# A language-model tower on one core: probabilities times values placed behind the first-pass scores in two of eleven units

## The diff under test

In the slots with `k` = 2 and `k` = 3, `pv` comes after the first-pass unit of the slot and no longer between the second-pass unit and the first-pass unit. No instruction is added or taken away, and the other engines' programs stay as they are.

```diff
                 for t in range(A2):
                     g, k = t // N2, t % N2
                     pass2_unit(s, g, k)
+                    if not last or t + LEAD < A1:
+                        pass1_unit(*ahead(s, t))
                     if k in (2, 3) and not (first and g == 0):
                         pv(s if g else b, (g - 1) % G, k)
-                    if not last or t + LEAD < A1:
-                        pass1_unit(*ahead(s, t))
                     if k == 6:
                         pv(s, g, 0)
                     if k == 10:
                         pv(s, g, 1)
```

## The program it belongs to

```python
h = one_hot(x, 8000) @ L0_tok_weight                       # embedding, (8, 512, 256)
# attention, on _layernorm(h)
Q, K, V = to_heads(split(layernorm(h) @ W_qkv.T))
Q, K = apply_rope(Q), apply_rope(K)
scores = where(causal, Q @ K.T / sqrt(16), -inf)
h = h + (softmax(scores) @ V) @ W_o.T
# experts, on z = _layernorm(h)
chosen = argmax(z @ gate_w.T)
h = h + z + (z @ expert_w[chosen].T)
```

## Baseline

| | |
|---|---|
| time, median of 3 runs | 605.09 us (605.03 to 606.36) |
| the profiled execution | 602.25 us, span 600.5 us |
| mean granted TensorE clock | 0.970 |
| busy: PE, PEld | 518.4 us (86%), 291.7 us (49%) |
| busy: DVE | 431.1 us (72%) |
| busy: ACT, POOL | 289.1 us (48%), 327.9 us (55%) |
| chain that ended last, by engine | PE 51%; DVE 20%; issue 10%; ACT 6%; POOL 5%; DMA 4% |
| windows 130 to 462 us: PE busy in each stretch of 54 or 56 us | 51.50, 53.23, 53.51, 52.15, 53.81, 54.08 us |
| the same windows: DVE busy | 43.80, 46.67, 47.32, 43.95, 45.47, 43.68 us |

### Profiler output for the unedited kernel

The page is one execution under the profiler, slowest core; times in us unless marked ns, Lnnn a source line. Parts: engine busy times, 40 slices in busy tenths (PEclk is TensorE's granted clock), DMA queues, the critical chain, the costliest instruction groups (busy, mean ns, idle before and its releaser), DMA issues.

```text
span 600.5 us, 11981 instructions
## 1 busy us (share of the span) xinstructions
PE 518.4 (86%) x3680; PEld 291.7 (49%) x3680; DVE 431.1 (72%) x1174; ACT 289.1 (48%) x553; POOL 327.9 (55%) x534
## 2 busy tenths in 40 slices
PE   0637979799999999999999999999999997799782
PEld 0323435345554555455545554555456554387561
DVE  3487767678987897789778977797768878466121
ACT  0030565447554755575456545654566555532220
POOL 4600488348645864686468646725672523547663
PEclk9987989899999999999999999999999999999797
DMA  4035233103321232133213321332133246468880
GB/s 135 18 101 156 109 85 90 36 16 83 88 75 56 80 91 72 58 80 91 81 46 84 92 81 46 84 83 95 28 88 82 90 71 91 146 194 277 270 258 9
DMA packets 47901, 57.33 MB, mean 95 GB/s; under 512 B 8786, under 2 KB 38641, under 8 KB 47705
## 3 DMA queue, kind: packets, MB, share of 16 engines
q1 hardware_dynamic: 40238, 41.08, 25.7%
q0 software_dynamic: 6016, 14.05, 6.3%
q10 hardware_dynamic: 1584, 1.44, 0.8%
HBM read 18.76 MB, written 16.07 MB: 58 GB/s over the span
## 4 chain that ended last, share of the span: by engine, by line
PE 51%; DVE 20%; issue 10%; ACT 6%; POOL 5%; DMA 4%; SPq 1%; ACTq 1%; POOLq 0%; DVEq 0%
PE ps L1046 10%; PE ps L1140 9%; PE ps L1121 8%; DVE negm L731 7%; PE ps L1103 7%; PE ps L1379 4%; PE ps L1054 4%; ACT probs L562 4%; PE ps L1037 3%; POOL qk L419 2%; PE ps L1151 2%; PE ps L1106 2%; DVE xr L702 2%; DVE qk L724 2%; SPq L289 1%
## 5 line engine op out<-in xcount | busy, mean ns | idle before, releaser
L731 DVE TENSOR_REDUCE negm<-ps 128x1 f32<-128x384 f32 (+3 forms) x352 | 218.7, 638 | 78.6 <-PE ps L1106 73.8
L562 ACT ACTIVATE probs<-ps 128x512 f32<-128x512 f32 (+1 forms) x352 | 190.3, 558 | 133.6 <-PE ps L1121 107.3
L433 POOL TENSOR_SCALAR_AFFINE_SELECT probs<-probs 128x128 f32<-128x128 f32 (+2 forms) x352 | 119.6, 349 | 203.6 <-ACT probs L562 196.4
L1121 PE MATMUL ps<-qs,ks 99*128 99x256 bf16 (+3 forms) x512 | 128.9, 303 | 10.8 <-ACT probs L562 10.6
L1103 PE MATMUL ps<-ks,qs 96*128 96x384 bf16 (+3 forms) x512 | 134.2, 307 | 2.8 <-DVE negm L731 2.5
L1140 PE MATMUL ps<-probs,vbuf 128*32 128x512 f32 (+3 forms) x1024 | 96.8, 451 | 4.0 <-POOL probs L433 4.0
L1121 PEld LDWEIGHTS ps<-qs,ks 99*128 99x128 bf16 x512 | 46.3, 99 | 76.9 <-ACT probs L562 37.0
L1106 PE MATMUL ps<-causal,idb 128*128 128x128 bf16 x384 | 82.7, 223 | 0.0
L1046 PE MATMUL ps<-xnT,wqk 128*128 128x512 f32 x128 | 69.1, 632 | 3.0 <-DVE qk L724 2.3
L1103 PEld LDWEIGHTS ps<-ks,qs 96*128 96x128 bf16 x512 | 47.8, 98 | 43.4 <-DVE negm L731 20.0
L518 ACT ACTIVATE xnT<-ps 128x256 f32<-128x256 f32 (+1 forms) x56 | 24.8, 444 | 77.6 <-PE ps L1366 43.5
(11 more groups left out here) (105 smaller groups left out, 649.3 us busy)
## 6 DMA issues: line engine op xcount, KB each, us to landing
qs<-parts SPq DMA_DIRECT2D x186, 64.0 KB
ks<-parts SPq DMA_DIRECT2D x176, 64.0 KB
qs<-routed_rows SPq DMA_DIRECT2D x20, 258.0 KB, 3.5
ks<-routed_rows SPq DMA_DIRECT2D x20, 258.0 KB, 3.8
routed_rows<-pad SPq DMA_DIRECT2D x9, 258.0 KB, 7.1
we<-in_w_exp SPq DMA_DIRECT2D x1, 2048.0 KB, 9.1
ks<-parts ACTq DMA_DIRECT2D x16, 64.0 KB
wqk<-in_w_qk SPq DMA_DIRECT2D x1, 512.0 KB, 3.7
```

The costliest lines, as they stand in the source:

```text
L433: nc.gpsimd.affine_select(out=v, in_=v, compare_op=ALU.is_ge, fill=zero, base=0, pattern=[[0, U2[k][2]], [1, P]], channel_multiplier=-1).t ...
L562: nc.scalar.activation(probs[:, n % RING, 0:w], ps[:, S2B + n % 2, 0:w], ACT.Exp, scale=HEAD_DIM ** -0.5).then_inc(exped.sem, 1)
L731: nc.vector.tensor_reduce(negm[:, g % 2, h0:h0 + n, i], ps[:, S1B + at % 3, 0:n * (i + 1) * P].rearrange("p (h w) -> p h w", h=n), AX.X, A ...
L1121: mm = pe.matmul(ps[:, S2B + at % 2, x_ * w:(x_ + 1) * w], ks[s.parity][:, hd, j * P:(j + 1) * P], qs[s.parity][:, hd, j * P:S], start=Tru ...
```

## On the chip

Run time went down by 0.6%.

With 20 runs of each, the kernel with the change takes 603.65 us (median, 598.16 to 607.13) and the kernel before 606.78 us (604.8 to 611.69). The ratio of the runs is 0.994, with a 95% interval of 0.9916 to 0.9964: faster by 0.6%, or by 2.2 to 5.1 us (the two medians alone are 3.1 us or 0.5% apart). The kernel before has a higher median here than the 605.09 us of the three runs ahead of the prediction, which are three of the 20.

The account below looks back on a forecast made before the run. The prediction took TensorE as the bound, busy for 94 to 97% between 130 and 462 us. Its terms, -0.5 + 0.5 us, summed to no change, 605.1 us, with a range of 603.0 to 607.5 us.

Parts of the forecast that it names:

- first-pass scores come up to 0.57 us earlier: In the changed slots, first-pass scores and VectorE come earlier, but VectorE isn't the bound: a gain of 0 to 1 us.
- the direct cost of the order: On TensorE in the changed slots, one entry and one exit of the values' matmuls remain at the same price: about nil.
- the later release of the probabilities' buffers: At a sequence's start buffers come free about 0.3 us later; may show once or twice in the last sequence, 0.3 us each.
- the way to slower: First-pass weight loads' hidden waits exposed, 0.35 us in about half of some 30 slots: 5 us, 610 us; slower's chance 0.18.

## Review

### Why the prediction was wrong

The prediction was no change, 605.1 us, with a chance of 0.16 for a gain of over 0.3%, which is what came. The kernel became 0.6% faster by the ratio of the runs, 603.65 us against 606.78 us by the medians. That 603.65 us lies in the range of 603.0 to 607.5 is luck. The range was laid around 605.1 us, and in 20 runs the kernel before took 1.7 us more than that.

**The main cause.** First-pass scores in two of a sequence's 44 slots reach VectorE earlier, and two later waits of TensorE go. With the new order in those two slots alone (14 and 24; 16 of the 60 places of the change) the time was 0.9926 of before; with it in the other 44 places, 1.0023, within the noise. From slot 14 it goes by VectorE's split of the maxima, two GpSimd operations of 2.1 us and ScalarE's middle part, behind which stand the exponentials that the second-pass unit of slot 21 needs: -0.46 us in each of six sequences, and -0.43 us with slot 14 changed alone. From slot 24 it goes by VectorE, which doesn't wait for TensorE again until the layer norm that the transposes of slot 34 need: -0.48 to -0.96 us in each of five sequences. Of that, 0.30 us in each is idle time closed. The rest is small VectorE operations that took less time where they now fall, and it isn't slot 24's own: with the two slots alone it was missing in two sequences, and slot 14 alone brought it in one. Both paths were also shortened from the other end, with TensorE's order unchanged. ScalarE's middle part two slots later gave -0.64 us at slot 21, and a piece of the other norm moved behind the awaited one gave -0.49 to -0.79 us before slot 35. That GpSimd hands on what VectorE wins is read from the timeline, where both of its operations start 0.76 us earlier; no run isolates it. What the other 44 places brought was 0.28 us once, and 0.5 us at one slot of the last sequence, a wait for VectorE's division.

**The step that failed.** The prediction said that first-pass scores come up to 0.57 us earlier "and VectorE with them; but it isn't the bound", and gave this 0 to 1 us. The steps at full clock sum to 6.3 us (2.8 and 3.5). VectorE was 82% busy over these stretches, and that average hid that after the maximum of slot 24 it ran for 10 us without a wait for TensorE, up to the layer norm that TensorE waited for. So the 0.31 us that it was idle just before came back to TensorE. The prediction also counted only what first-pass units wait for maxima themselves (0.6 us). The price of late maxima was paid elsewhere: between 120 and 480 us TensorE waited 6.1 us for exponentials and 2.8 us for the layer norm, which now are 3.6 and 0. And the page of before had GpSimd waiting 6.0 us for the split maxima (the low part, line 424; 3.2 us now); the prediction never followed that wait to the engines behind it.

**Nearly right: the direct cost of the order.** The prediction took one entry and one exit of the values' matmuls as before, at the same price, and so nil. But where they now stand ahead of a float32 matmul, the slot is 0.04 to 0.05 us longer (slot 25 of sequence 4 took 1.92 us instead of 1.87 us; slot 14, which has such a matmul behind it in the last sequence alone, loses its 0.04 us there alone). With five such slots a sequence that is 1.2 us in all.

**Right: the later release of the probabilities' buffers.** The prediction had ScalarE wait longer for it, hidden but for 0.3 us once or twice in the last sequence. ScalarE waited 24.3 us for it instead of 21.9 us, 14 times in each, and the second-pass units near a sequence's start came at most 0.05 us later in sequences 1 to 6. In the last sequence slots 2 and 4 were 0.28 and 0.24 us longer, close to the forecast, and slot 6 gave it back; with the new order everywhere but in slots 14 and 24 it was the same.

**Not seen: the way to slower.** The prediction feared that weight loads' 33 hidden waits for maxima, 11.5 us, would become visible. They became 20 waits and 7.2 us. The number of places was 60, not up to 59.

**What the clock does to the comparison.** At full clock the steps leave 4.7 us in sequences 1 to 6, after the small losses and a new wait in one sequence for keys that hadn't landed, and 0.8 us in the last, 5.5 us together. The 20 runs of each show less, 3.1 us between the medians and 2.2 to 5.1 us by the ratio. The runs don't say whether the difference is the clock: over 20 runs the mean granted clock was 0.9586 with the change, over 19 runs of before on another occasion 0.9605, but 0.9571 with the new order in the 44 places other than slots 14 and 24, which is no faster at all. Runs at one clock are the better measure. Twelve runs of before at 0.957 to 0.959 took 609.8 us (median), and seven with the order changed in the two slots alone at 0.955 to 0.959, on the same chip, 604.05 us: 5.8 us less, for steps that sum to 6.2 us with the last sequence.

### What to carry to other kernels

Don't ask whether the fed engine bounds the kernel on average; look for the stretch in which it has its last idle time before somebody waits for it, because an idle piece closed ahead of such a stretch can come back in full, as 0.30 us did in each of five sequences here. What comes on top, as 0.31 to 0.53 us did here, may be a matter of where small operations fall: look whether it comes in every repeat and in every variant before counting on it. Follow an operation that moves through every engine behind it, in the order in which each in-order engine works: here 0.45 us on TensorE came back seven slots later by way of four engines. And where only a few of many moved places pay, keep only those: by the traces the two slots alone kept all of the net gain and had none of the small losses in sequences 1 to 6, though the times don't tell that kernel from the whole change.

### What the runs showed of the hardware

**A long GpSimd operation holds up a short VectorE one until it ends.** A VectorE cast of 128x16 elements takes 0.17 us, and 2.07 us when a GpSimd operation of 2.13 us between two tensors has begun 0.09 us before it; a tensor-tensor operation of the same size takes 0.18 us, and 2.06 us beside the next such GpSimd operation. Without the wait that kept the two apart the kernel took 628.67 us, 20 us more than before.

The Trainium skill, "SBUF — State Buffer", section "Who interferes with whom", says of a VectorE instruction in a mode that uses two ports, which a cast can enter, that whichever of the two engines issues first gets the shared pair of ports for the whole instruction and the other "fully blocks". It also says that a VectorE instruction with two inputs in SBUF, as the tensor-tensor operation here, contends with a GpSimd instruction that reads SBUF. The trace agrees for a GpSimd operation that came first; the other order isn't shown here. Each of the two VectorE operations ended 0.03 us or less after the GpSimd operation that had started before it.

**The granted clock is most of the spread between runs.** Runs of one kernel differed by up to 9 us; in 20 runs of the kernel after, a straight line through times and clocks gives 5.4 us more for 0.01 less in mean granted clock, and 3.2 to 5.6 us in three other sets of 10 to 19 runs. Short stretches at 1.2 GHz fell at other places in each execution, also where TensorE hardly paused: in the ten from 345 to 355 us of the trace of after it was busy 10.00 us at a mean clock of 0.83, where before it was busy 9.37 us at 1.00.
